# Cross-attention and a ternary feed-forward on eight cores: steps of eight heads, scores in 64 by 64 tiles, and other orders of start, end and copies

### What does this kernel compute?

```python
x = x + xattn(layernorm(x), ctx_1024)      # x [32,112,256], ctx [32,375,256]
x = x + ffn(layernorm(x))
# xattn: 16 heads of 64
lat, ctx = layernorm(latents)*w + b, layernorm(context)*w + b
q = lat @ Wq; k, v = split(ctx @ Wkv)      # Wq [256,1024], Wkv [256,2048]
attn = softmax(clip(q k^T * 64**-0.5, -11, 11))
out = (attn @ v) @ Wo + bo
# ffn: ternary weights w, scales s
h = silu(x @ w1.T * s1) * (x @ w2.T * s2)  # 256 -> 1024
h = gelu(h @ h1.T * t1); h = gelu(h @ h2.T * t2)   # 1024 -> 1024, exact gelu
return h @ w3.T * s3                        # 1024 -> 256
```

### What was edited?

A step (group) now holds four pairs of heads, so there are 8. Row sums and value products of the group before come first, then the scores of the group, then projections; the output projection is made once for each example. The scores' keys are padded to 384 and each 128-row chunk is cut into two tiles of 64 rows, for both heads of a pair. The scores have three slots of two banks; row sums and value products go into the ring of the projections. The last two pairs are handled apart in a drain. The first context is loaded over two queues, its high parts come straight from PSUM, and the small vectors arrive with the first keys' weights. The copies within HBM go in pieces of 512 columns, three in flight, the load in pieces of 1024, two in flight. The looks and the second decision are placed otherwise.

```diff
-SC, SP_ = 3, SK // 3
+SC, SP_ = 3, P
+SKP = SC * SP_
+HALF = SP_ // 2
...
-LOOKS_AFTER = (2, 5)
+LOOKS_AFTER = (5, 7)
...
-WARM_UPS, WARM_UPS_BETWEEN = 18, 4
+WARM_UPS, WARM_UPS_BETWEEN = 16, 3
...
+GROUP = 4
+GROUPS = E * PAIRS // GROUP
+NORM_AT = {0: 1, 2: 2, 4: 3}
+VECTOR_ROOTS = (0, 1)
+ROWS_AT = {5: 0, 6: 1}
+LOOKS_BEFORE = {5: 2, 7: 3}
+LOOKS_BEHIND = {4: 2, 5: 3, 6: 2}
+COPY, COPY_LANES = 512, 3
+LOAD, LOAD_LANES = 1024, 2
...
+def users_of_group(t):
+
+    users = [("S", t - 1), ("P", t - 1)] if t else []
+    users += [("QK", g) for g in PAIRS_OF[t]]
+    values = [("V",) + u for u in values_of(t)]
+    if t == GROUPS - 1:
+        values.insert(0, ("Z", 0))
+    users += values + [("K",) + u for u in keys_of(t)] + [("Q", m) for m in queries_of(t)]
+    users += [("W", e) for e in output_of(t)] + [("X", e, k) for e in turns(t) for k in range(KC)]
+    return users + [("T", e) for e in rows_of(t)]
...
+RINGS, SLOTS = 2, 3
+RING = [u for u in USERS if u[0] in "KVQSP" and u not in PROLOGUE]
...
                 def copy_ff(first, end):
-                    sp.dma_start(ff_copy[:, first:end], io["ff"][:, first:end]).then_inc(ff_copied, 16)
+                    for n in range(first // COPY, end // COPY):
+                        lane = n % COPY_LANES
+                        if n >= COPY_LANES:
+
+                            sp.wait_ge(ff_copied[lane], in_lane(lane, COPY_LANES, n))
+                        part = slice(n * COPY, (n + 1) * COPY)
+                        sp.dma_start(ff_copy[:, part], io["ff"][:, part]).then_inc(ff_copied[lane], 16)
...
-                for c in range(SC):
-                    sp.dma_start(ctx_in[0][0:WIDE_ROWS, c, :], io["ctx0"][c, 0:WIDE_ROWS, :]).then_inc(chunk_loaded[c], 16)
-                load_kv("K0")
+                for c in (0, 2):
+                    sp.dma_start(ctx_in[0][:, c, :], io["ctx0"][c]).then_inc(chunk_loaded[c], 16)
+                sp.dma_start(raw_first[:], io["first"]).then_inc(kv_in["K0"], 16)
...
                     for c in range(SC):
+                        for first in (0, HALF):
+                            for h in range(2):
+                                rows = slice(h * D, (h + 1) * D)
+                                last = nc.tensor.matmul(banks[first:first + HALF, slot_bank(g, h), c * NQ:(c + 1) * NQ],
+                                                        keys[rows, m, c * SP_ + first:c * SP_ + first + HALF],
+                                                        q_full[rows, m, e * NQ:(e + 1) * NQ], start=True, stop=True)
...
-                            last = nc.tensor.matmul(banks[0:SP_, first + h, c * NQ:(c + 1) * NQ],
-                                                    keys[rows, m, c * SP_:(c + 1) * SP_],
-                                                    q_full[rows, m, e * NQ:(e + 1) * NQ], start=True, stop=True)
...
+                def group(t):
+                    if t:
+                        sum_rows(t - 1)
+                        pv(t - 1)
+                    for g in PAIRS_OF[t]:
+                        qk(g)
...
+                    for unit in values_of(t):
                         project_v(*unit)
...
+                    for e in output_of(t):
+                        project_o(e)
+                    for e in turns(t):
+                        transpose_ctx(e)
...
+                    sum_rows(GROUPS - 1)
                     for n in range(2):
                         last_dens(n)
+                    pv(GROUPS - 1)
                     for n in range(2):
                         last_values(n)
-                    project_o(STEPS - 2)
+                    transpose_rows(e - 1)
+                    open_banks(("W", e))
+                    pe.wait_ge(o_split, GROUPS - 1)
+                    add_outputs(e, range(GROUP))
...
+                def split_first_ctx():
+
+                    dve.wait_ge(smalls_in, 1)
+                    for k in range(KC):
+                        wait_ready(dve, ("X", 0, k))
+                        if k == 1:
+                            wait_emptied(dve, ("X", 0, 0), "A")
+                        nc.vector.tensor_scalar(ctxT_hi[0][:, k, :], bank(("X", 0, k))[:, 0:SKP], lnc_w[:, k:k + 1], lnc_b[:, k:k + 1],
+                                                ALU.mult, ALU.add).then_inc(head_done, 1)
...
+                def reciprocal_of_sums(t):
+                    cols = slice(0, len(SUMMED_OF[t]) * NQ)
+                    wait_ready(dve, ("S", t))
+                    nc.vector.reciprocal(rden[:, cols], bank(("S", t))[:, cols]).then_inc(rden_ready, 1)
```

More of the change, by code:

```diff
@@ L23 @@
 KC = DIM // P
-SC, SP_ = 3, SK // 3
+SC, SP_ = 3, P
+SKP = SC * SP_
 SKE = SK + 1
+KEYS_IN = [min(SP_, SK - c * SP_) for c in range(SC)]
+HALF = SP_ // 2
 PAIRS = H // 2
@@ L52 @@
 SMALLS = sum(SMALL_COLS.values())
+FIRST_COLS = KC * (KV_COLS["K0"][1] - KV_COLS["K0"][0])
 V_LOW = [(0, c) for c in range(SC)]
 V_HIGH = [(1, c) for c in range(SC)]
[L62 to L81, removed]
@@ L84, in queries_of @@
[L84 to L107, removed]
@@ new lines, with group_of, in_lane @@
+GROUPS = E * PAIRS // GROUP
+LAST_PAIRS = 2
+PAIRS_OF = [list(range(GROUP * t, GROUP * (t + 1))) for t in range(GROUPS)]
+FINAL = PAIRS_OF[-1][-LAST_PAIRS:]
+SUMMED_OF = PAIRS_OF[:-1] + [PAIRS_OF[-1][:-LAST_PAIRS]]
+NORM_AT = {0: 1, 2: 2, 4: 3}
[3 more added lines that the diff above has]
+LOOKS_BEHIND = {4: 2, 5: 3, 6: 2}
+FIRST_KEYS = GROUP + 2
+COPY, COPY_LANES = 512, 3
+LOAD, LOAD_LANES = 1024, 2
+def group_of(g):
+    return g // GROUP
+def in_lane(lane, lanes, segments):
+    return 16 * len(range(lane, segments, lanes))
@@ new lines, in keys_of, with queries_of, values_of, output_of @@
+def keys_of(t):
+    e, half = divmod(t + 1, 2)
+    return [(e, GROUP * half + n) for n in range(FIRST_KEYS - GROUP if t == 0 else 0, GROUP)] if t + 1 < GROUPS else []
+def queries_of(t):
+    return list(range(GROUP, PAIRS)) if t == 0 else []
+def values_of(t):
+    e, half = divmod(t, 2)
+    return [(e,) + hc for hc in (V_HIGH if half else V_LOW)] if t else []
+def output_of(t):
+    return [t // 2 - 1] if t and t % 2 == 0 else []
+def turns(t):
+    return [t // 2 + 1] if t % 2 == 0 and t // 2 + 1 < E else []
@@ new lines @@
+PROLOGUE = ([("X", 0, k) for k in range(KC)] + [("K", 0, m) for m in range(GROUP)] + [("V", 0) + hc for hc in V_LOW]
+            + [("L", k) for k in range(KC)] + [("K", 0, m) for m in range(GROUP, FIRST_KEYS)] + [("Q", m) for m in range(GROUP)])
+DRAIN = [("S", GROUPS - 1), ("P", GROUPS - 1), ("T", E - 2), ("W", E - 1), ("T", E - 1)]
+FF_UNITS = ([(g, m) for m in range(HC) for g in "GH"] + [("M", m) for m in range(HC - 2)] + [("Z", 1)]
+            + [("M", m) for m in range(HC - 2, HC)] + [("N", m) for m in range(HC)] + [("F", r) for r in range(E)])
@@ L117 @@
+USERS = PROLOGUE + [u for t in range(GROUPS) for u in users_of_group(t)] + DRAIN + FF_UNITS
+ORDER = [u for u in USERS if u[0] != "QK"]
 PLACE = {u: n for n, u in enumerate(ORDER)}
-assert len(PLACE) == len(ORDER)
+assert len(PLACE) == len(ORDER) and len(set(USERS)) == len(USERS)
 def readers(unit):
-    if unit[0] == "V":
-        return "A"
-    return {"X": "AD", "L": "A", "Q": "A", "K": "A", "W": "Y", "T": "AD", "Z": "D",
+    return {"X": "AD", "L": "A", "Q": "A", "K": "A", "V": "A", "S": "R", "P": "O", "QK": "E", "W": "Y", "T": "AD", "Z": "D",
@@ L134, in count, with slot_bank, banks_of, user_before @@
 def count(engine, unit):
[L136 to L143, removed]
+    return sum(engine in readers(u) for u in USERS[:USERS.index(unit) + 1])
+RINGS, SLOTS = 2, 3
+RING = [u for u in USERS if u[0] in "KVQSP" and u not in PROLOGUE]
 PROBS, SUMS = 4, 4
-FF_BANKS = [(len(RING) - 2) % RINGS, MIXED] + list(range(SCORES, MIXED)) + [OUT, (len(RING) - 1) % RINGS]
+def slot_bank(g, n):
+    return RINGS + 2 * (g % SLOTS) + n
+def banks_of(user):
+    if user in PROLOGUE:
+        return [PROLOGUE.index(user) % 8]
+    if user in RING:
+        return [RING.index(user) % RINGS]
+    if user[0] == "QK":
+        return [slot_bank(user[1], n) for n in range(2)]
+    if user[0] == "X":
+        return [slot_bank(PAIRS_OF[2 * user[1] - 1][2], user[2])]
+    if user == ("Z", 0):
+        return [slot_bank(FINAL[0] - 1, 0)]
+    if user == ("W", E - 1):
+        return [slot_bank(FINAL[1] + 1, 1)]
+    if user == ("T", E - 1):
+        return [slot_bank(FINAL[1], 1)]
+    if user == ("T", E - 2):
+        return [slot_bank(FINAL[1] + 1, 0)]
+    if user[0] == "W":
+        return [slot_bank(PAIRS_OF[2 * user[1] + 3][0], 0)]
+    if user[0] == "T":
+        return [slot_bank(PAIRS_OF[user[1] + 6][0], 1)]
+    return [FF_BANKS[FF_UNITS.index(user) % 8]]
+FF_BANKS = (banks_of(("T", E - 2)) + banks_of(("S", GROUPS - 1)) + banks_of(("P", GROUPS - 1))
+            + [slot_bank(FINAL[0], 0), slot_bank(FINAL[1], 0), slot_bank(FINAL[0], 1)] + banks_of(("W", E - 1)) + banks_of(("T", E - 1)))
 assert sorted(FF_BANKS) == list(range(8))
+def user_before(user, bank):
```

(195 more changed lines are left out.)

404 lines of the change are left out of this document (167 added, 237 removed).

### What does the profiler show before the change?

The page is one execution under the profiler, slowest core; times in us unless marked ns, Lnnn a source line. Parts: engine busy times, 40 slices in busy tenths (PEclk is TensorE's granted clock), DMA queues, the critical chain, the costliest instruction groups (busy, mean ns, idle before and its releaser), DMA issues.

```text
span 243.8 us, 4694 instructions; the slowest of 8 cores (239.3 to 243.8 us)
## 1 busy us (share of the span) xinstructions
PE 231.8 (95%) x1892; PEld 209.2 (86%) x1892; DVE 146.3 (60%) x310; ACT 110.9 (45%) x202; POOL 57.8 (24%) x123
## 2 busy tenths in 40 slices
PE   7899969989999999999999999989999999999992
PEld 7799848978988898898898888879999998999992
DVE  1898657747457844766662666185894993133333
ACT  2477863544344434478776674233764222111110
POOL 1000485644732434641241244000000000000000
PEclk9999999999999999999999999999999999999999
DMA  4999999998379997969000000298200000000002
GB/s 116 286 337 231 164 194 161 186 153 149 133 258 387 261 216 130 202 124 324 3 3 0 3 0 4 86 344 321 112 3 0 1 0 3 0 0 0 3 0 81
DMA packets 4739, 30.33 MB, mean 124 GB/s; under 512 B 638, under 2 KB 2165, under 8 KB 3820
## 3 DMA queue, kind: packets, MB, share of 16 engines
q1 hardware_dynamic: 4040, 29.51, 49.1%
q10 hardware_dynamic: 676, 0.49, 0.7%
HBM read 29.54 MB, written 11.99 MB: 170 GB/s over the span
## 4 chain that ended last, share of the span: by engine, by line
PE 89%; DVE 4%; issue 2%; DMA 2%; ACT 1%; SPq 0%
PE banks L541 36%; PE banks L772 26%; PE banks L630 9%; PE banks L651 8%; PE banks L830 3%; PE banks L659 2%; DMA ctx_in<-in_ctx_dram 2%; PE banks L549 1%; DVE rden L1119 1%; PE banks L669 1%; PE banks L678 0%; ACT seen L934 0%; PE banks L710 0%; ACT keys L900 0%; PE banks L585 0%
## 5 line engine op out<-in xcount | busy, mean ns | idle before, releaser
L483 POOL TENSOR_TENSOR sums<-probs 125x224 f32<-125x224 f32 x30 | 20.4, 681 | 81.5 <-DVE probs L1114 77.1
L1114 DVE TENSOR_SCALAR probs<-probs 125x672 f32<-125x672 f32 x32 | 20.9, 658 | 31.0 <-ACT probs L945 29.1
L1119 DVE RECIPROCAL rden<-banks 128x224 f32<-128x224 f32 x15 | 23.3, 1551 | 8.7 <-PE banks L659 8.7
L945 ACT ACTIVATE probs<-banks 125x672 f32<-125x672 f32 x32 | 22.1, 732 | 11.9 <-PE banks L630 11.8
L1051 ACT ACTIVATE full<-banks,smalls 128x448 f32<-128x448 f32 x16 | 10.0, 635 | 38.2 <-PE banks L772 38.2
L900 ACT COPY keys<-banks 128x375 f32<-128x375 f32 x32 | 15.0, 475 | 25.5 <-PE banks L541 25.0
L630 PE MATMUL banks<-q_full,keys 64*125 64x112 f32 x384 | 25.0, 276 | 0.2 <-ACT q_full L909 0.2
L630 PEld LDWEIGHTS banks<-q_full,keys 64*125 64x125 f32 x384 | 22.2, 185 | 3.0 <-issue 1.4
L651 PE MATMUL banks<-probs,v 125*64 125x112 f32 x360 | 20.9, 263 | 2.5 <-issue 2.5
L772 PE MATMUL banks<-b_hi,h 128*128 128x448 f32 x64 | 23.3, 364 | 0.0
L772 PE MATMUL banks<-b_lo,h 128*128 128x448 f32 x64 | 23.3, 364 | 0.0
(11 more groups left out here) (161 smaller groups left out, 485.4 us busy)
## 6 DMA issues: line engine op xcount, KB each, us to landing
ff_early<-ff_copy SPq DMA_DIRECT2D x1, 6144.0 KB, 25.7
ff_copy<-in_ff_dram SPq DMA_DIRECT2D x1, 5120.0 KB, 49.8
ff_copy<-in_ff_dram SPq DMA_DIRECT2D x1, 4096.0 KB, 52.8
h<-ff_copy SPq DMA_DIRECT2D x1, 4096.0 KB, 16.3
ff_copy<-in_ff_dram SPq DMA_DIRECT2D x1, 2048.0 KB, 35.9
ctx_in<-in_ctx_dram SPq DMA_DIRECT2D x3, 360.0 KB
raw_kv_K<-in_wkv_K_dram SPq DMA_DIRECT2D x4, 256.0 KB, 6.9
raw_q<-in_wq_dram SPq DMA_DIRECT2D x4, 256.0 KB, 8.9
```

The lines of the kernel that those rows point to most:

```text
L483: nc.gpsimd.tensor_tensor(total, p[:, :, 0, :], p[:, :, 1, :], ALU.add).then_inc(half_summed, 1)
L945: nc.scalar.activation(probs[:, g % PROBS].rearrange("p h c n -> p h (c n)"), banks[0:SP_, first:first + 2, 0:SC * NQ], ACT.Exp).then_inc( ...
L1114: nc.vector.tensor_scalar(p, p, float(np.exp(-CLIP)), float(np.exp(CLIP)), ALU.max, ALU.min).then_inc(clipped, 1)
L1119: nc.vector.reciprocal(rden[:], mixed[:, 2 * NQ:4 * NQ]).then_inc(rden_ready, 1)
```

### How fast was the old version?

| | us |
|---|---|
| median of 3 runs (lowest, highest) | 253.16 (242.65, 272.09) |
| profiled execution, its own time | 245.54 |
| profiled execution, span of the slowest core | 243.8 |
| spans of the 8 cores | 239.3 to 243.8 |
| TensorE busy | 231.8 (95%) |
| VectorE, ScalarE, GpSimd busy | 146.3, 110.9, 57.8 |

### What did the forecast say?

TensorE, busy almost without a break up to about 232 us, was taken as the bound. Terms of -9 from the 243.8 us span gave 235, plus 1.7 launch 237; returning bank waits made it 238 us, range 231 to 249.

### What happened to the run time?

Faster: a run takes 4.8% less time than it did.

The changed kernel takes 232.51 us (median of 4 runs, 232.24 to 232.56). Against the kernel before the ratio is 0.9524, 95% interval 0.9429 to 0.962: 4.8% faster, or 11.6 us by the ratio. The chip has a second, slower state, so the ratio goes by fast runs alone, and of the kernel before those are the ones of 242.65 and 245.49 us, not the 253.16 and 272.09 us of the table. The profiled execution took 232.55 us, its slowest core has a span of 230.7 us against 243.8.

The account below looks back on a forecast made before the run.

Parts of the forecast that it names:

- Scores in 64x64 tiles: Attention scores: 768 records of 64x64 at 30 ns each cost 23 us, against 25.0 us for 384 records: -2 us.
- Half as many changes of tile shape: TensorE in attention: half as many steps mean half as many changes of tile shape, about -1 us.
- TensorE stood 2.4 us in the third step for the sums: Attention's third step: sums now come after a whole group's key and query products, so the gap goes: -2.4 us.
- The shorter gaps: TensorE's gaps shorter than the one in the third step: about -0.8 us.
- The copies in lanes: Copies in lanes should finish before the looks; they were given no gain.
- The drain: End of attention: value products and last denominators go beside VectorE's row of reciprocal, product and clipping: -2 us.
- The start: First context, landing 4.4 us after issue: two queues and heads taken straight from PSUM give -0.8 us.
- Reciprocals of double width: Reciprocals twice as wide, about 3 us, hide behind value products and scores.
- The way to the slower side: Four tiles' weight loads follow one another: 50 ns a record, scores 38 us, about 250 us; slower by over 2%: 0.12.

### Why was the prediction right in its direction and range, and wrong in its sizes?

The forecast was 238 us in a range of 231 to 249, faster by over 2% with a chance of 0.66; measured were 232.5 us, 4.8% faster. The sum named 9 us from six terms; 11.6 us came. That they lie so near is in part luck, as 2.4 us of the 9 were for a stop that had been misread, and another term came out four times as large. **The main cause of the measured gain is that TensorE, busy for 95% of the span, gets through the attention's short products faster. The new order of the steps is worth about 8 us, 4.0 of them by an estimate for 24 fewer changes of tile shape at a measured 0.165 us each, and scores in four tiles instead of two are worth 2.3 us. This gain comes only because the copies within HBM go in small pieces.** With the copies put back alone into three large transfers ("bulk") the kernel took 245.15 to 249.5 us, no better than the 244 us before.

- **Scores in 64x64 tiles, forecast -2 us at 30 ns a record.** Right. A record takes 26.7 ns against 62.5, and with the wide tiles of 64x128 put back alone the kernel took 234.8 us, 2.3 us more. The Trainium skill, "TensorEngine Tiling (Array Packing)", section "Tiling Modes", lists 64x64 as four independent tiles; the trace agrees, as 96 records on them take less than 48 on two tiles (2.56 and 2.87 us).
- **Half as many changes of tile shape, forecast -1 us.** Right in kind, but it came out four times as large. Products of a second shape spread among the scores cost 7.9 us more than the same products in one place, for 48 changes: 0.165 us each, or an estimated 4.0 us for the 24 that the change saves, which lie between other shapes. The same page of the Trainium skill says in "Key Properties" that a change of tiling mode drains TensorE; the two runs agree in that a change costs time.
- **TensorE stood 2.4 us in the third step for the sums, which the new order would end.** This is the step that failed. The profile marked it as "issue", and GpSimd's sums had ended at 31.8 us, before the stop began at 33.7. What came late was an instruction packet: it moved on the DMA queue of kind "instruction" from 33.6 to 35.2 us, and TensorE started again at 36.1. Six of the eight cores had no such stop. With the bulk copies cut into pieces of 512 columns, three in flight, the load behind them cut too, and nothing else changed, the kernel before has stops of 0.2 us at most and took 243.35 us, a ratio of 0.9968. The order was not the cure: the new order with wide tiles and bulk copies stops for 3.3 to 7.0 us on every core.
- **The shorter gaps, forecast -0.8 us.** Right. Between the start and the drain TensorE waited 1.0 us for keys, values and queries on the slowest core before, and for none of them on the slowest core after.
- **The copies in lanes (small pieces, few in flight), forecast to give nothing.** Wrong for the changed kernel, though near for the one before (0.3%). The lanes do not speed anything up; they keep away stops that smaller tiles and the new order bring. Small tiles alone in the kernel before made it 255.6 us, 4.6% slower. In the changed order with wide tiles, the lanes are worth 243.9 - 234.8 = 9.1 us (8.8 us by the ratios to the kernel before). Had the change come without them, its other parts would have earned nothing.
- **The drain, forecast -2 us.** Right in kind: from the end of the last value projection to the first product behind the last transposes it is 10.8 us instead of 12.2, so 1.4 us.
- **The start, forecast -0.8 us.** The first key product begins at 9.61 instead of 11.39 us, 1.8 us sooner, and 1.0 us of it is left at the first query product.
- **Reciprocals of double width hide behind other products.** Right, by little: 2.97 us of reciprocal lead a chain over VectorE and GpSimd that reaches TensorE at 52.2 us, just when it needs the sums.
- **The way to the slower side,** a record of 50 ns on four tiles and 250 us, did not come. A time near 250 us did come with bulk copies, by another way that the forecast did not name.

With lanes and wide tiles in both, the new order itself is worth 243.35 - 234.8 = 8.5 us, or 7.8 us by the ratios. Of this an estimated 4.0 us are changes of shape; the start, the drain and the shorter gaps, read from the traces, are 1.0, 1.4 and 1.0 us, where the drain's figure contains some of the changes of shape. The other 1 us or so was not taken apart.

What starves TensorE during the bulk copies is its supply of instructions. The profile shows no semaphore that holds it while it stands, and the stops vanish with the lanes. The profile has a DMA queue of kind "instruction" with 20 packets and 0.33 MB, 16.5 KB a packet; the kernel before had 17, and the changed kernel has 756 more records of TensorE, so a packet serves some 250 of them. In the changed order with wide tiles, the packet that TensorE needs next starts between 37.0 and 39.7 us with the lanes, and nothing stops. With bulk copies it starts between 43.2 and 47.5 us, and TensorE stands from about 43 us until 0.8 to 1.3 us after the packet has ended, on all eight cores. All 61 stops above 1 us in the four profiles with bulk copies end so, 0.7 to 1.6 us after such a packet, those of the kernel before too.

The Trainium skill, "Advanced Engine Details and Errata", section "ISA Cache", gives a cache of instructions in lines of 16 KB, 256 instructions each, which fits the packet. The Trainium skill, "DMA: Bandwidth & Descriptors", section "Queues, rings and completion order", has each DMA engine serve the queues in turn, packet by packet, so that such a refill could stand in line with the copies. The traces show that it comes late; what it waited behind they do not show.

### What carries over to other kernels?

When TensorE is the bound and its products are short, count the changes of tile shape beside the columns: here one cost 0.165 us, as much as six records of the scores. Before small tiles or a denser order go in, cut bulk transfers that run beside them into pieces with few in flight. Look for waits marked "issue" on all cores, not on the slowest alone, and for a packet of the instruction queue that ends just before the wait does. Test parts of a change together as well as one by one: lanes alone gave 0.8 us, tiles alone cost 11.5 us, and both with the new order gained 11.6 us.

### What was not expected of the hardware?

- A stop of 7.0 us in which TensorE waited for its own instructions: with bulk copies their packet started up to 47.5 us, with lanes by 39.7 us. The stop was followed by a granted clock of 0.50 for at least 3.0 us, so it cost more than its length.
- A change of tile shape cost 0.165 us by time and 0.15 us by the trace, between 128x128 and 64x64.
- The scores' records in a run of 48 took 59.8 ns each, in a run of 24 62.5 ns: part of the price of a short run is its entry, by an estimate 2 x 1.50 - 2.87 = 0.13 us (the rows of the short run are 125 wide, not 128).
- Four tiles of 64x64 took 26.7 ns a record, not half but 0.45 of the 59.8 ns on two tiles of 64x128.
